# An expert stage in 35 blocks of 256 rows in place of 19 blocks of 512

## The chip, the cores and the metric

The kernel runs on one core of one Trainium2 chip. The metric is device microseconds of one execution. A core has five queues that run in order and beside each other: TensorE (PE, with its weight loads as PEld), VectorE (DVE), ScalarE (ACT), GpSimd (POOL) and SyncE (SP), which issues most DMAs. They meet at semaphores only.

## What is computed

One layer of a perceiver on x of 128 x 32 rows of 512: cross attention over a context, self attention, and a mixture of four experts, each with a residual. The change touches the third part:

```python
logits = x @ router_w + router_b
probs = jax.nn.softmax(logits, axis=-1)
_, top2 = jax.lax.top_k(probs, 2)
...
for e in range(e_total):
    member = (top2 == e).any(-1)
    ...
    q = (xg @ wq[e] + bq[e]).reshape(b, s, h, hd)
    k = (xg @ wk[e] + bk[e]).reshape(b, s, h, hd)
    v = (xg @ wv[e] + bv[e]).reshape(b, s, h, hd)
    att = jnp.einsum('bqhd,bkhd->bhqk', q, k) * sm_scale
    att = jnp.where(validg[:, None, None, :], att, -1000000000.0)
    att = jax.nn.softmax(att, axis=-1)
    y = jnp.einsum('bhqk,bkhd->bqhd', att, v).reshape(b, s, d)
    y = y @ wo[e] + bo[e]
    out = out.at[bidx, order].add(wg[..., None] * y)
```

b is 128 sequences of 32 rows, and each row goes to two of four experts, so 8192 rows are attended within their sequence and expert.

## The kernel before

Four phases follow each other: norm_phase and cross_phase (to about 1430 us), self_phase with the router (to about 2015), moe_phase (to the end). The router sorts the rows by expert into a scratch tensor, and moe_phase walks over it in blocks of N = 512 rows, each with one expert. As an expert's rows need not fill its last block, there are TOK * 2 / N + EXPERTS - 1 = 19 blocks, which is 76 tiles of 128 rows, whatever the routing.

A matrix product keeps fp32 precision by three passes: weights and rows are each split into a high part, which ScalarE rounds (`w_hi` line 2477, `rows_hi` 2526, `output_hi` 2549), and a low part, which GpSimd or VectorE subtracts (`w_lo` 2155, `output_lo` 2185, `rows_lo` 2702); `product` (2233) runs high x high, high x low and low x high for each quarter of the 512 inputs, twelve matmuls, in two halves of six.

TensorE's order is written out by hand. `body` (2390) of block s handles the four tiles of block s in slots and between them the products of block s + 1. A tile's slot: four groups of transposes of the exponentials (`turn`, all through the one PSUM bank bank_t, copied out by ScalarE three times and by VectorE the fourth time in `turned`), the scores of the next tile (`scores`), the attention sums (`sums`, bank_o), their transposes (`turn_sums`) and, between these, eight half products from the list ORDER (keys k, queries q, values v, output projection o) on two alternating banks bank_k. Lines 2437 and 2438 put the next tile's scores behind the fourth transposes. In a block's last slot the rows of block s + 2 are transposed (`turn_rows`) into xt, of which there is one.

VectorE's order (`body` 2775): the fourth copy, then four times `shift` (a maximum and an addition per group of heads, which ScalarE's `exps` follow), `normalise` and `output` of the tile, `total_of`, and `add_bias` (2749) of an older tile towards the end of a slot, on rows that GpSimd has gathered (`rows_in` 2163). GpSimd adds the product to them and scatters them (`rows_out` 2173). ScalarE's order (`body` 2578): copies, `result` (the product out of its bank), `keys`, `queries`, `values`, exponentials, and the conversions of the weights of later blocks, at most two in a row. SP (2097): `load_w` and the loads of rows, codes and values, each behind the semaphore that frees its buffer. Values pass through DRAM (`store_v`, `load_v`) to be shifted by half a tile.

## Time and profile before

| | us |
|---|---|
| median of 3 runs (3476.71 to 3477.79) | 3477.05 |
| profiled execution, own time | 3473.06 |
| its span, first to last instruction | 3471.3 |

| engine | busy us of the span | share |
|---|---|---|
| PE | 3182.8 | 92% |
| PEld | 2511.2 | 72% |
| DVE | 1991.7 | 57% |
| ACT | 1492.2 | 43% |
| POOL | 1345.5 | 39% |

Busy time of a matmul is from its start to a modelled end, and matmuls overlap, so a price of TensorE is best taken as the distance from one start to the next. Weight loads run beside matmuls. A row of a timeline joins neighbouring instructions of one kind: start, length of the joined piece, engine, line, operation, names and shape, count, and in brackets the idle time ahead and who ended it.

### The profile page before, as it was taken

To read this page: it belongs to the slowest core of one execution; us is meant where nothing else is said; L and a number is where in the kernel's file an instruction comes from. 1 tells how busy PE (TensorE), PEld (TensorE's weight loads), DVE (VectorE), ACT (ScalarE), POOL (GpSimd) and SP (SyncE) were. 2 spreads that over 40 slices of the span, in tenths; PEclk is the share of its full clock that TensorE was granted. 3 is DMA by queue.
4 is the path that set the end of the run, shared out by engine and by line. 5 is a ranking of instruction groups with operands and counts; after the bars stand their busy time and mean duration, and the time that the engine had idled before them with its cause. 6 is when DMAs were issued, how large, how long until landed. Compare 5 with 4: busy or idle time off the path is not lost. (4 is left out here: it accounts for less than half of the span.)

```text
span 3471.3 us, 100880 instructions
## 1 busy us (share of the span) xinstructions
PE 3182.8 (92%) x40545; PEld 2511.2 (72%) x40545; DVE 1991.7 (57%) x3880; ACT 1492.2 (43%) x3031; POOL 1345.5 (39%) x1140
## 2 busy tenths in 40 slices
PE   8609999999999999599999759999999999999996
PEld 6507777777777777378778647788777888778885
DVE  5105444455454554266665516777777777777674
ACT  3204544544454454222222125555555555555542
POOL 1002222222222222355564434554545545455453
PEclk9859999999999999699999879999999999999997
DMA  4491112121111211212311244454444444444431
GB/s 157 180 385 58 59 55 60 54 65 56 56 59 54 65 56 43 82 55 76 111 67 64 83 148 132 157 169 140 149 145 141 159 149 151 159 151 155 157 109 46
DMA packets 262642, 383.31 MB, mean 110 GB/s; under 512 B 85219, under 2 KB 150884, under 8 KB 251878
## 3 DMA queue, kind: packets, MB, share of 16 engines
q1 hardware_dynamic: 222182, 276.36, 24.6%
q0 software_dynamic: 17280, 51.41, 4.1%
q10 hardware_dynamic: 22912, 51.72, 3.9%
q8 instruction: 199, 3.26, 0.4%
q14 instruction: 69, 0.57, 0.1%
HBM read 263.31 MB, written 122.36 MB: 111 GB/s over the span
## 5 line engine op out<-in xcount | busy, mean ns | idle before, releaser
L2240 PE MATMUL e_bank_k<-e_xt,e_w 128*128 128x512 f32 x1824 | 496.9, 411 | 2.4 <-ACT e_kt L2511 2.4
L2160 POOL TENSOR_TENSOR e_w<-e_raw,e_w 128x1024 fp32r<-128x1024 f32 x152 | 366.9, 2437 | 156.2 <-ACT e_w L2480 155.8
L628 PE MATMUL c_bank_k<-c_cth,c_wk 128*128 128x512 f32 x1536 | 415.0, 412 | 0.8 <-DVE c_vend L921 0.8
L628 PE MATMUL c_bank_k<-c_wv,c_cth 128*128 128x512 f32 x1536 | 414.3, 411 | 0.0
L789 ACT ACTIVATE c_probs<-c_bank_s,c_negmax 128x257 f32<-128x257 f32 x512 | 236.8, 473 | 332.6 <-DVE c_negmax L875 240.3
L2240 PEld LDWEIGHTS e_bank_k<-e_xt,e_w 128*128 128x128 f32 x1824 | 324.1, 190 | 75.8 <-issue 9.6
L869 DVE COPY c_v<-c_bank_k 128x512 f32<-128x512 f32 x256 | 177.0, 691 | 292.3 <-PE c_bank_k L628 290.3
L628 PEld LDWEIGHTS c_bank_k<-c_cth,c_wk 128*128 128x128 f32 x1536 | 271.4, 190 | 81.5 <-issue 26.2
L628 PEld LDWEIGHTS c_bank_k<-c_wv,c_cth 128*128 128x128 f32 x1536 | 269.8, 189 | 80.8 <-issue 26.0
L2538 ACT ACTIVATE e_ex<-e_ex 128x512 f32<-128x512 f32 x304 | 190.0, 630 | 248.0 <-DVE e_ex L2715 247.1
L2179 POOL TENSOR_TENSOR e_y<-e_y,e_x 128x512 f32<-128x512 f32 x76 | 97.7, 1285 | 449.4 <-DVE e_x L2754 255.3
L578 POOL TENSOR_TENSOR c_tail<-c_vl,c_probs 128x128 f32<-128x128 f32 x128 | 52.2, 408 | 553.7 <-ACT c_probs L789 553.7
L2240 PE MATMUL e_bank_k<-e_w,e_oth 128*128 128x512 f32 x912 | 247.5, 415 | 6.6 <-POOL e_oth L2187 6.6
L561 POOL TENSOR_TENSOR c_cth<-c_ct,c_cth 128x1024 fp32r<-128x1024 f32 x64 | 152.9, 2388 | 239.4 <-ACT c_cth L771 239.4
L660 PE MATMUL c_bank_t<-c_ident,c_probs 128*128 128x128 f32 x1024 | 154.4, 274 | 92.1 <-ACT c_probs L789 90.8
L2240 PE MATMUL e_bank_k<-e_w,e_xt 128*128 128x512 f32 x912 | 236.0, 405 | 0.0
L776 ACT ACTIVATE c_kt<-c_bank_k,c_bias 128x512 f32<-128x512 f32 x256 | 176.5, 690 | 136.7 <-PE c_bank_k L628 135.9
L2713 DVE TENSOR_REDUCE e_negmax<-e_bank_s 128x4 f32<-128x512 f32 x304 | 207.3, 682 | 28.4 <-PE e_bank_s L2331 28.4
L660 PEld LDWEIGHTS c_bank_t<-c_ident,c_probs 128*128 128x128 f32 x1024 | 127.7, 141 | 127.4 <-ACT c_probs L789 91.4
L2715 DVE TENSOR_TENSOR e_ex<-e_bank_s,e_negmax 128x512 f32<-128x512 f32 x304 | 210.1, 691 | 10.5
L2343 PE MATMUL e_bank_t<-e_ident,e_ex 128*128 128x128 f32 x1216 | 184.5, 275 | 24.2 <-ACT e_pt L2547 24.2
L2343 PEld LDWEIGHTS e_bank_t<-e_ident,e_ex 128*128 128x128 f32 x1216 | 148.2, 141 | 74.9 <-issue 37.1
(255 smaller groups left out, 6044.8 us busy)
## 6 DMA issues: line engine op xcount, KB each, us to landing
e_raw<-w SPq DMA_DIRECT2D x76, 1024.0 KB, 6.1
e_vw<-values_scratch SPq DMA_DIRECT2D x152, 256.0 KB, 4.1
rows_scratch<-c_pad ACTq DMA_DIRECT2D x4, 9520.0 KB, 32.1
c_ct<-ctx_t SPq DMA_DIRECT2D x128, 256.0 KB, 3.2
e_xr<-rows_scratch SPq DMA_DIRECT2D x19, 1024.0 KB, 6.0
values_scratch<-e_vs SPq DMA_DIRECT2D x76, 256.0 KB, 2.0
n_x<-x SPq DMA_DIRECT2D x8, 1024.0 KB, 5.3
q_scratch<-n_qt ACTq DMA_DIRECT2D x8, 1024.0 KB, 4.5
```

The lines of the kernel that those rows point to most:

```text
L561: nc.gpsimd.tensor_tensor(cth[b][1][:], ct[b][:], cth[b][0][:].bitcast(F32), ALU.subtract).then_inc(s_ct_lo, 1)
L628: last = nc.tensor.matmul(bank_k[k][:], lhs, rhs, start=(c == 0 and q == 0), stop=(c == CC - 1 and q == 2))
L660: last = nc.tensor.transpose(bank_t[:, r * P:(r + 1) * P], probs[j % 2][:, r, u * P:(u + 1) * P], ident[:])
L776: nc.scalar.activation(kt[b][:, g, :, 0:LM], bank_k[k][:].rearrange("p (s k) -> p s k", s=PAIR), ACT.Identity, bias=bias[:, 1, g:g + 1]).t ...
L789: nc.scalar.activation(probs[b][:, r, :], bank_s[r][:, 0:LK], ACT.Exp, bias=negmax[b][:, r:r + 1], accum_out=total[b][:, r:r + 1]).then_in ...
L869: nc.vector.tensor_copy(v[b][:, s, u, :], bank_k[k][:]).then_inc(s_k_free[k], 1)
L2160: nc.gpsimd.tensor_tensor(w[m][1][:, c], raw[RAW[m]][:, c], w[m][0][:, c].bitcast(F32), ALU.subtract).then_inc(s_w_split, 1)
L2240: last = nc.tensor.matmul(bank_k[bank][:], lhs, rhs, start=(c == 0 and q == 0), stop=(c == C - 1 and q == 2))
L2343: last = nc.tensor.transpose(bank_t[:, g * P:(g + 1) * P], ex[:, r, g, :], ident[:])
L2538: nc.scalar.activation(ex[:, r], ex[:, r], ACT.Exp, scale=scale).then_inc(s_exp, 1)
L2713: nc.vector.tensor_reduce(negmax[:, r, :], bank, X, ALU.max, negate=True).then_inc(s_max, 1)
L2715: nc.vector.tensor_tensor(ex[:, r], bank, bc_last(negmax[:, r, :], P), ALU.add).then_inc(s_shift, 1)
```

## The change

A block has NB = 256 rows, two tiles (TB); BLOCKS = 35, so 70 tiles. raw, bias_qk and bo get more buffers (raw one per matrix in place of two in all). A keys or queries product covers two groups of 128 outputs with 256 rows each: a half is twelve matmuls with 256 moving columns (c over four quarters, three passes) in place of six with 512; v and o products are as they were. All loops are unrolled with tables of when each bank is used. The products of the first block are split on VectorE (`w0_lo`) and no longer on GpSimd. The order on every queue is new. Of the diff, constants and the new orders:

```diff
-SUPS = TOK * 2 // N + EXPERTS - 1
-MTILES = SUPS * SUP
-ROWS = SUPS * N
+NB = 2 * P
+TB = NB // P
+BLOCKS = TOK * 2 // NB + EXPERTS - 1
+MTILES = BLOCKS * TB
+ROWS = BLOCKS * NB
...
+    ORDER = (("k", 0), ("k", 1), ("q", 0), ("v", 0), ("o", 0), ("q", 1), ("v", 1), ("o", 1))
...
+                    g = 2 * i + part
+                    for c in range(C):
+                        for q, (a, d) in enumerate(PASSES):
+                            last = nc.tensor.matmul(bank_k[bank][:, part * NB:(part + 1) * NB],
+                                                    w[m][a][:, c, g * P:(g + 1) * P], xt[d][:, c, :],
+                                                    start=(c == 0 and q == 0), stop=(c == C - 1 and q == 2))
...
+            def scores(s, j):
...
+                elif s < LAST:
+                    for i in range(2):
+                        wait_free(pe, chunk_at[s, ("k", i)])
...
+            for s in range(BLOCKS):
+                n = s + 1
+                load_bo(e[s], s)
+                if n <= LAST:
+                    load_set(e[n], at[n], n)
+                if s + 2 <= LAST:
+                    load_w(e[s + 2], s + 2, VQ)
+                    load_bias_qk(e[s + 2], s + 2)
+                if s + 3 <= LAST:
+                    e.append(expert(s + 3))
+                    at.append(first_row(s + 3))
+                if n <= LAST:
+                    store_v(n, 0)
+                if s + 3 <= LAST:
+                    load_w(e[s + 3], s + 3, KQ)
+                if s + 2 <= LAST:
+                    load_codes(at[s + 2], s + 2)
+                load_v(s, 1)
+                if n <= LAST:
+                    load_w(e[n], n, OQ)
+                    store_v(n, 1)
+                if s + 3 <= LAST:
+                    load_w(e[s + 3], s + 3, QQ)
+                if n <= LAST:
+                    load_v(n, 0)
+                if s + 3 <= LAST:
+                    load_rows(at[s + 3], s + 3)
...
+            for s in range(BLOCKS):
+                more = s + 2 <= LAST
+                if s > 0:
+                    output_lo(s * TB - 1)
+                    rows_out(s - 1, 0)
+                if more:
+                    for k in range(2):
+                        w_lo(s + 2, KQ, k)
+                output_lo(s * TB)
+                for k in range(2):
+                    w_lo(s, OQ, k)
+                if s > 0:
+                    rows_out(s - 1, 1)
+                else:
                     pool.wait_ge(s_zero_out, 32)
+                if more:
+                    for k in range(2):
+                        w_lo(s + 2, QQ, k)
+                rows_in(s, 0)
+                rows_in(s, 1)
+                if more:
+                    for k in range(2):
+                        w_lo(s + 2, VQ, k)
...
+                half("k", 0, 0)
+                turn(s, 0, 0)
+                half("k", 0, 1)
+                turn(s, 0, 1)
+                half("k", 1, 0)
+                turn(s, 0, 2)
+                half("k", 1, 1)
+                turn(s, 0, 3)
+                scores(s, 1)
+                half("q", 0, 0)
+                half("q", 0, 1)
+                sums(s, 0)
+                half("v", 0, 0)
+                turn_sums(s, 0)
+                half("v", 0, 1)
+                if going:
+                    turn_codes(n)
+                half("o", 0, 0)
+                half("o", 0, 1)
+                turn(s, 1, 0)
+                half("q", 1, 0)
+                turn(s, 1, 1)
+                half("q", 1, 1)
+                turn(s, 1, 2)
+                half("v", 1, 0)
+                turn(s, 1, 3)
+                if going:
+                    scores(n, 0)
+                half("v", 1, 1)
+                if s + 2 <= LAST:
+                    turn_rows(s + 2, 0)
+                sums(s, 1)
+                if s + 2 <= LAST:
+                    turn_rows(s + 2, 1)
+                half("o", 1, 0)
+                turn_sums(s, 1)
+                half("o", 1, 1)
...
+            for s in range(BLOCKS):
+                n = s + 1
+                going = s < LAST
+                more = s + 2 <= LAST
+                if s > 0:
+                    result(s - 1, 0)
+                turned(s, 0, 0)
+                if s > 0:
+                    output_hi(s - 1, 1)
+                turned(s, 0, 1)
+                if going:
+                    keys(n, 0)
+                turned(s, 0, 2)
+                if going:
+                    keys(n, 1)
+                if more:
+                    w_hi(s + 2, KQ, 0)
+                    w_hi(s + 2, KQ, 1)
+                exp(s * TB + 1, 0)
+                exp(s * TB + 1, 1)
+                if going:
+                    queries(n, 0)
+                exp(s * TB + 1, 2)
+                exp(s * TB + 1, 3)
+                if going:
+                    values(n, 0)
+                output_hi(s, 0)
+                if s > 0:
+                    result(s - 1, 1)
+                turned(s, 1, 0)
+                w_hi(s, OQ, 0)
+                turned(s, 1, 1)
+                if going:
+                    queries(n, 1)
+                w_hi(s, OQ, 1)
+                turned(s, 1, 2)
+                if more:
+                    w_hi(s + 2, QQ, 0)
+                if going:
+                    values(n, 1)
+                if more:
+                    rows_hi(s + 2, 0)
+                if going:
+                    exp(n * TB, 0)
+                    exp(n * TB, 1)
+                if more:
+                    rows_hi(s + 2, 1)
+                if going:
+                    exp(n * TB, 2)
+                    exp(n * TB, 3)
+                if more:
+                    w_hi(s + 2, QQ, 1)
+                    w_hi(s + 2, VQ, 0)
+                    w_hi(s + 2, VQ, 1)
...
+            for s in range(BLOCKS):
+                n = s + 1
+                going = s < LAST
+                more = s + 2 <= LAST
+                if s > 0:
+                    for j in range(TB):
+                        add_bias(s - 1, j)
+                turned(s, 0, HG - 1)
+                for r in range(HG):
+                    shift(s * TB + 1, r)
+                    if r == 1:
+                        normalise(s, 0)
+                output(s, 0)
+                for r in range(HG):
+                    total_of(s * TB + 1, r)
+                if going:
+                    edges(n)
+                    codes(n)
+                settings(s)
+                turned(s, 1, HG - 1)
+                if going:
+                    shift(n * TB, 0)
+                if more:
+                    rows_lo(s + 2, 0)
+                if going:
+                    shift(n * TB, 1)
+                normalise(s, 1)
+                if more:
+                    rows_lo(s + 2, 1)
+                if going:
+                    shift(n * TB, 2)
+                output(s, 1)
+                if going:
+                    shift(n * TB, 3)
                     for r in range(HG):
+                        total_of(n * TB, r)
```

In that order of listing these are the block loops of SyncE, GpSimd, TensorE, ScalarE and VectorE; n is s + 1, `going` is s < LAST, `more` is s + 2 <= LAST. The router writes tables for 35 blocks in place of 19, with steps of 256 rows.

## Rows read from the trace of the kernel before

**Rows 1.** Busy time by stretch: PE, PEld, DVE, ACT, POOL (count), clock, DMA share, GB/s

```profile
2600.00:2900.00 300.00, 295.10 (x3513) 240.06 (x3512) 218.53 (x338) 157.65 (x264) 157.48 (x100) 1.00 0.45 148
```

**Rows 2.** TensorE's timeline, one tile: start, length, engine, line, names, count [idle before]

```profile
2395.10 0.63 PE L2343 MATMUL e_bank_t<-e_ident,e_ex 128*128 128x128 f32 x4 [0.65 <-ACT e_pt L2547]
...
2410.50 0.60 PE L2343 MATMUL e_bank_t<-e_ident,e_ex 128*128 128x128 f32 x4
...
2410.85 1.64 PE L2240 MATMUL e_bank_k<-e_xt,e_w 128*128 128x512 f32 x6
...
2416.01 0.60 PE L2343 MATMUL e_bank_t<-e_ident,e_ex 128*128 128x128 f32 x4
...
2416.54 0.42 PE L2322 MATMUL e_bank_s<-e_codes_k,e_codes_q 26*64 26x512 bf16 x8
...
2417.87 1.67 PE L2240 MATMUL e_bank_k<-e_xt,e_w 128*128 128x512 f32 x6
...
2419.47 2.06 PE L2356 MATMUL e_bank_o<-e_vw,e_pt 128*64 128x32 f32 x64
...
2421.46 3.07 PE L2240 MATMUL e_bank_k<-e_w,e_xt 128*128 128x512 f32 x12
...
2424.36 0.60 PE L2365 MATMUL e_bank_o<-e_ident,e_on 128*128 128x128 f32 x4
```

**Rows 3.** TensorE's timeline: first products, and first scores of blocks 0 and 18, a late tile

```profile
2035.65 24.03 PE L2240 MATMUL e_bank_k<-e_xt,e_w 128*128 128x512 f32 x96
...
2078.69 0.65 PE L2322 MATMUL e_bank_s<-e_codes_k,e_codes_q 26*64 26x512 bf16 x8
...
3379.90 0.42 PE L2322 MATMUL e_bank_s<-e_codes_k,e_codes_q 26*64 26x512 bf16 x8
...
3410.47 0.42 PE L2322 MATMUL e_bank_s<-e_codes_k,e_codes_q 26*64 26x512 bf16 x8
```

**Rows 4.** Weight loads in the timeline, router's products of four columns

```profile
1896.24 0.97 PEld L1355 LDWEIGHTS a_bank_s<-r_rw,r_xt 128*128 128x128 f32 x8
```

**Rows 5.** VectorE's timeline, a late add_bias and the pairs behind it

```profile
2431.18 5.11 DVE L2754 SCALAR_TENSOR_TENSOR e_x<-e_bo,e_wt,e_x 128x512 f32<-128x512 f32 x1
...
2436.81 0.67 DVE L2713 TENSOR_REDUCE e_negmax<-e_bank_s 128x4 f32<-128x512 f32 x1
...
2437.51 0.69 DVE L2715 TENSOR_TENSOR e_ex<-e_bank_s,e_negmax 128x512 f32<-128x512 f32 x1
...
2438.12 0.68 DVE L2713 TENSOR_REDUCE e_negmax<-e_bank_s 128x4 f32<-128x512 f32 x1
```

**Rows 6.** ScalarE's timeline: keys, two conversions of weights, copies, an exponential

```profile
2378.76 0.69 ACT L2509 ACTIVATE e_kt<-e_bank_k,e_bias_qk 128x512 f32<-128x512 f32 x1
...
2379.33 0.30 ACT L2511 ACTIVATE e_kt<-e_bank_k,e_bias_qk 128x32 f32<-128x32 f32 x1
...
2392.46 2.01 ACT L2480 ACTIVATE e_w<-e_raw 128x1024 fp32r<-128x1024 f32 x2
...
2394.36 0.59 ACT L2547 ACTIVATE e_pt<-e_bank_t 128x512 f32<-128x512 f32 x1
...
2440.88 0.63 ACT L2538 ACTIVATE e_ex<-e_ex 128x512 f32<-128x512 f32 x1 [0.69 <-DVE e_ex L2715]
```

**Rows 7.** GpSimd's timeline: two weight splits, a sum and its scatter

```profile
2431.00 4.72 POOL L2160 TENSOR_TENSOR e_w<-e_raw,e_w 128x1024 fp32r<-128x1024 f32 x2
...
2436.43 1.29 POOL L2179 TENSOR_TENSOR e_y<-e_y,e_x 128x512 f32<-128x512 f32 x1 [0.70 <-DVE e_x L2754]
...
2438.55 1.03 POOL L2181 DMA_INDIRECT out<-e_y,e_put  x1 [0.83 <-POOL e_y L2179]
```

**Rows 8.** Instructions by tile, e_x: time to landing of its gathers

```profile
DMA to landing us min/median/max: 2.1/4.1/8.0
```

**Rows 9.** TensorE's timeline ahead of the first scores, two gaps

```profile
2074.72 0.66 PE L2287 MATMUL e_bank_t<-e_ident,e_xr 128*128 128x128 f32 x4 [3.35 <-DVE e_xt L2706]
...
2076.79 1.11 PE L2287 MATMUL e_bank_t<-e_ident,e_xr 128*128 128x128 f32 x4 [1.41 <-DVE e_xt L2706]
```

More of the change, by code:

```diff
@@ new lines, in moe_phase, with place_chunk, place @@
+    LAST = BLOCKS - 1
+    KW = HALO + 2 * NB + HALO
+    ORDER = (("k", 0), ("k", 1), ("q", 0), ("v", 0), ("o", 0), ("q", 1), ("v", 1), ("o", 1))
+    chunk_at = {}
+    t_at = {}
+    o_at = {}
+    split_at = {}
+    def place_chunk(s, what):
+        chunk_at[s, what] = (len(chunk_at) % 2, len(chunk_at) // 2)
+    def place(table, key):
+        table[key] = len(table)
+    for kind in "kqv":
+        for i in range(2):
+            place_chunk(-1, (kind, i))
+    for n in range(2):
+        for i in range(2):
+            place(t_at, ("rows", n, i))
@@ new lines, in moe_phase @@
+    place(o_at, ("codes", 0))
+    for m in (KQ, QQ, VQ):
+        place(split_at, (1, m))
+    for s in range(BLOCKS):
+        for what in ORDER:
+            if (what[0] == "o" or s < LAST) and (s, what) != (0, ("o", 0)):
+                place_chunk(s, what)
+        for j in range(TB):
+            for r in range(HG):
+                place(t_at, ("turn", s, j, r))
+            place(o_at, ("sums", s, j))
+            place(o_at, ("turned", s, j))
+            if j == 0 and s < LAST:
+                place(o_at, ("codes", s + 1))
+        if s + 2 <= LAST:
+            for i in range(2):
+                place(t_at, ("rows", s + 2, i))
+            place(split_at, (s + 2, KQ))
+        place(split_at, (s, OQ))
+        if s + 2 <= LAST:
+            place(split_at, (s + 2, QQ))
+            place(split_at, (s + 2, VQ))
@@ L2228, in _, with weights @@
             output_lo(MTILES - 1)
-            rows_out(LAST, SUP - 1, 0, (0, 6 + 8 * LAST + 2))
+            rows_out(LAST, 0)
+            rows_out(LAST, 1)
         @block.tensor
         def _(pe):
-            def product(bank, u, part, pairs):
-                if part == 0:
-                    need(pe, s_k_free[bank], u)
-                for c in (0, 1) if part == 0 else (2, 3):
-                    for q, (a, d) in enumerate(PASSES):
-                        lhs, rhs = pairs(c, a, d)
-                        last = nc.tensor.matmul(bank_k[bank][:], lhs, rhs, start=(c == 0 and q == 0),
-                                                stop=(c == C - 1 and q == 2))
+            def weights(n, m, k):
+                if n == 0 and m != OQ:
+                    pe.wait_ge(s_w0_split, 2 * (KQ, QQ, VQ).index(m) + k + 1)
+                else:
+                    pe.wait_ge(s_w_split, 2 * split_at[n, m] + k + 1)
@@ L2305, in scores, with turn_codes @@
[L2305 to L2317 removed]
+            def turn_codes(n):
+                pe.wait_ge(s_mk_in, 128 * n + 128)
+                due(pe, s_o_free, o_at["codes", n])
+                for t in range(TB):
+                    nc.tensor.transpose(bank_o[:, t * P:(t + 1) * P], wide(mk[:, t]), ident[:])
+                nc.tensor.transpose(bank_o[:, NB:NB + 2 * HALO], wide(mk[0:2 * HALO, TB]),
+                                    ident[0:2 * HALO, 0:2 * HALO]).then_inc(s_o, 1)
@@ L2385, in _ @@
-            for c in range(C):
-                turn_rows(4 + c if c < 3 else 2, 1, c)
+            for i in range(2):
+                turn_rows(0, i)
+            for kind in "kq":
+                for i in range(2):
+                    for part in range(2):
+                        chunk(-1, (kind, i), part)
+            turn_codes(0)
+            for i in range(2):
+                for part in range(2):
+                    chunk(-1, ("v", i), part)
+            for i in range(2):
+                turn_rows(1, i)
@@ new lines, in _ @@
+            rows_hi(0, 0)
+            w0_hi(KQ, 0)
+            rows_hi(0, 1)
+            w0_hi(KQ, 1)
+            w0_hi(QQ, 0)
+            keys(0, 0)
+            w0_hi(QQ, 1)
+            keys(0, 1)
+            w0_hi(VQ, 0)
+            w0_hi(VQ, 1)
+            queries(0, 0)
+            queries(0, 1)
+            for k in range(2):
+                w_hi(1, KQ, k)
+            values(0, 0)
+            values(0, 1)
+            for i in range(2):
+                rows_hi(1, i)
+            for k in range(2):
+                w_hi(1, QQ, k)
@@ new lines, in _ @@
+            for r in range(HG):
+                exp(0, r)
+            for k in range(2):
+                w_hi(1, VQ, k)
+            for s in range(BLOCKS):
+                n = s + 1
+                going = s < LAST
[50 more added lines that the diff above has]
+                    w_hi(s + 2, VQ, 1)
@@ L2656, in _ @@
+            output_hi(LAST, 1)
+            result(LAST, 0)
+            result(LAST, 1)
         @block.vector
```

1019 lines of the change are left out of this document (361 added, 658 removed).

## The prediction, before the change was run

> **What bounds the kernel now.** The first view is the busy time by stretch [rows 1]. From 2600 to 2900 us, the middle of the expert stage, TensorE is busy for 295.1 of 300 us at the full granted clock, VectorE for 218.5, ScalarE for 157.7, GpSimd for 157.5. The stage is bound by TensorE, and the other four queues have room on average. The second view is TensorE's timeline, from which I take prices as distances between starts [rows 2]: four transposes 0.35 us (2410.50 to 2410.85); a half product of six matmuls 1.45 (twelve from 2421.46 to 2424.36 in 2.90); scores 1.33, and 1.86 from the start of the transposes ahead of them to their end (2416.01 to 2417.87); sums of a tile 1.99. Where ScalarE's copy out of bank_t is late, the next transposes start 0.15 behind it (2395.10 against a copy that ends at 2394.95) [rows 2, 6]. Third, the scores: those of block 0 start at 2078.69 and those of block 18 at 3379.90 [rows 3], so a block of four tiles takes 1301.2/18 = 72.3 us and a tile 18.07. From the scores of the last tile but one (3410.47) to the end of the span are 60.8 us.
>
> **What the change removes and adds.** 76 tiles become 70; at 18.07 each that alone is 108 us less. Weights are fetched, converted and split per block, so 76 matrices become 140. Per block of two tiles ScalarE still converts eight half matrices, about 1.0 us each (two in 2.01) [rows 6], and GpSimd still splits eight, 2.36 each [rows 7]. For GpSimd that makes 8 x 2.4, two products' splits at 1.3, two sums at 1.3 with 0.8 and 1.0 behind them, and two gathers at 1.0: 30 us of every block. That is hidden only while a block takes longer. SP issues 64 more loads of 1 MB; the DMA share in the stretch is 0.45 [rows 1], and twice the weights over a block of about 40 us leave it under 0.8, so I cost them at nothing; without that cover the first to be late would be load_v(s, 1), which SP now issues behind store_v, load_w and eight code loads. I count about 2 us of slack there. The extra columns in the router's tables (35 instead of 19) are below 1 us in all.
>
> **The unknown price: a product of 256 columns.** Keys and queries run twelve matmuls of 256 columns where they ran six of 512, each with its own weight load. No row has that shape. From below: eight loads of 128x128 with next to no columns behind them take 0.97 us, 0.11 apart [rows 4]. From above: a 512-column matmul takes 0.242 (2.90/12), of which 0.029 is more than 512 columns at 2.4 GHz; if that part is fixed, 256 columns cost 0.107 + 0.029 = 0.136. I take 0.12, half the 512-column price, to which the shape is nearest: a half then stays at 1.45. If loads could not run beside matmuls at all it would be 0.21; that is a rival below. The Trainium skill (TensorE: Matmul & The Clock Gate, Back-to-back issue gap) lists 262 cycles for 256 columns, an estimate of 0.109; with it the block below would be 0.8 us shorter and the whole 27 us.
>
> **TensorE's own work per new block**: 16 halves 23.2, eight groups of transposes 2.8, two scores 3.0, two sums 4.0, two transposes of sums 0.7, rows 0.7, codes 0.35: 34.8 us. If nothing else bound, 34 blocks would save a lot. The order on the other queues decides whether it can.
>
> **The loop that I find.** bank_t is single: the second transposes of a block wait until ScalarE has copied out the first (`turned(s, 0, 0)`). In the new order ScalarE does that copy only behind exp 3 of the tile, three conversions (`w_hi` Q1, V0, V1) and `result`. In the old order no conversion stood there, and there were eight halves after the scores where there are now six with only short pieces between. I follow one turn, 0 being the end of scores(n, 0):
> A. VectorE: a pair of max and add takes 1.31 (2436.81 to 2438.12) [rows 5]. Pair 0 ends at 1.3. `rows_lo` 0 waits for v11 (1.45), its transposes (0.6) and ScalarE's copy (0.6): 2.7 to 3.3. Pair 1 to 4.6. The second copy of rows stands behind exp 1 on ScalarE: 5.9; `normalise` fits in that wait; `rows_lo` 1 to 6.5. Pair 2 to 7.8, `output` to 8.4; exp 3 can start 1.4 behind the start of pair 3 and ends at 10.4 (0.6) [rows 6]. Three conversions 13.4, `result` 14.0, copy and release 0.75: second transposes at 14.75. TensorE itself would be there at 10.9, so it stands 3.9 us.
> B. Two groups of transposes and two halves, 3.6: 18.35. Then scores(s, 1) would follow "directly", but it waits for `keys` of the product just made: 0.2 to arrive, two wide and two narrow activations (0.69 for 512 and 0.30 for 32 columns [rows 6], so about 0.48 for 256; overlapped 1.2 in all), 0.1 back: 19.85, a second stall of 1.0. This wait is new: in the old order the keys of the block were long done. Scores 21.2, two halves 24.1, sums and arrival 26.2.
> C. `normalise` 0.6 and pairs 2 and 3 (2.6) and `output` 0.75, for which `turn_codes` now waits on bank_o: 30.15; codes 30.5; two halves 33.4; two transposes and two halves 37.0; `queries` and a conversion of O stand ahead of the third copy: 39.8; last transposes and scores 1.86: 41.65.
> So a block takes about 41.7 us, 34.8 of it TensorE's.
> A second loop ties with it. `w_lo` Q1 on GpSimd follows that late conversion (11.5 to 13.9), and behind it are queued both `rows_in`: issues at 14.1 and 15.3, landing 4.1 later by the median [rows 8], at 18.2 and 19.4. `add_bias` of both tiles now stands at the head of VectorE's block, in front of `turned(s, 0, 3)`, for which the sums wait. GpSimd meanwhile splits V0 and V1 and the product, 16.5 to 22.6. An add_bias of 0.74 took 5.11 beside two splits of 4.72 [rows 5, 7], as it reads two tiles of SBUF. If it waits for all three: 23.2, the second 23.9, copy 24.5, two pairs 27.1 where loop one has 26.2: 42.6 us. If it slips between them, loop one holds. I take 42.1, the middle.
>
> **The sum.** Start: 96 of the old 144 products of block 0 take 24.0 us from 2035.65 on, so all take 36, and the scores start at 2078.69 [rows 3]. Half the products (18) and two turns of rows instead of four (4 us of 8) bring that to 2057; VectorE's splits in place of GpSimd's let them begin some 4 us earlier: 2053, an estimate, give or take 7. Then 34 x 42.1 = 1431 to the scores of block 34, whose two tiles have no products of a next block, like the last two before: 61. Together 3545 us of span. The profiled execution lies 1.8 above its span (3473.06 against 3471.3), and the median of the runs shown 4.0 above that: **3551 us**, 2.1% slower. With 0.111 to 0.136 a matmul (72 of the 96 lie on the loop: -0.65 to +1.15 us) a block takes 41.0 to 43.75; with the start that is 3507 to 3614, the range of this forecast alone.
>
> **Rivals.**
> 1. TensorE stays the bound, faster (0.16). The wait for the second transposes is gone if exp 3 and the conversions end 4 us earlier than I sum. For it: none of the queues is full on average [rows 1], and work per tile falls to 17.4. Against it: every step in A is an in-order step with its own row. At 34.8 us of work plus the 2 to 3 us that a block now loses to short waits, 37 us: 2053 + 1258 + 61 + 6 = 3378. The sign turns at 39.9 us a block, so the loop would have to be 1.8 us shorter than my lower reading, or 1.1 shorter than with the cheapest product.
> 2. The clock falls in each block (0.14). The stall in A is a gap of 3.9 us with little before and behind it. In the prologue a gap of 3.35 was followed by transposes at the full clock (0.66), and after the next gap of 1.41 they took 1.11, half speed [rows 9]. If k10, k11 and the transposes beside them run at half clock, a block takes 2.9 us more: 45.0, 3650; every second block: 3600. The Trainium skill (TensorE: Matmul & The Clock Gate, HAM oscillation) warns of just such loops, in which a wait between bursts throttles each turn anew; no row of the steady stretch has such a gap, so none shows it there.
> 3. Weight loads don't hide behind 256 columns (0.04): 0.21 a matmul, 72 x 0.09 = 6.5 us more a block: 48.6, 3772. Against it: loads and matmuls of the transposes, 128 columns each, already go 0.09 to 0.11 apart.
> 4. The loop is near 39.9 and the gain of six tiles just pays for it (0.05): 3470 to 3484.
> That the scores follow the fourth transposes directly is no change of its own by the listing: lines 2437 and 2438 already do so. I give it no term but the wait on `keys`.
>
> **How the numbers follow.** Forecast 0.61, rivals 0.16, 0.14, 0.04, 0.05. A measurement of this kernel tells about 0.2% (7 us) from no change. Faster 0.16, within 0.2% 0.05, slower 0.79. Leaving out rivals 1 and 3 (0.20) the range is 3470 to 3650.
>
> **What would show it.** In the new trace: scores(n, 0) of successive blocks 42 us apart; second transposes of each block released by ScalarE's copy, some 4 us of idle ahead of them; scores(s, 1) released by `keys`, 1 us; `turn_codes` released by `output`; an e_x add_bias that lasts several us at the head of VectorE's block; half products of twelve matmuls in 1.45; TensorE's busy share near 0.84. A block under 40 us, or second transposes without a wait, would make the prediction wrong; slow k1 halves would be rival 2.

## The result and the profile after

The changed kernel takes **3602.19 us** (median of 4 runs, 3596.5 to 3607.78) where the kernel before takes 3476.88 (3475.56 to 3477.79): ratio 1.0361, 95% interval 1.0343 to 1.0379. It is 125 us slower; the forecast was 3551, 74 us slower. The profiled execution has a span of 3597.9 us, and by the terms of the sum:

| term of the span | predicted us | measured us |
|---|---|---|
| to the first scores | 2053 | 2051.1 |
| 34 blocks to the scores of block 34 | 1431 (42.1 each) | 1490.3 (43.83 each) |
| tail behind them | 61 | 56.5 |
| span | 3545 | 3597.9 |

The miss lies in the block; the two other terms took 6 us of it back. The 34 blocks are not alike: the first, with no output of an earlier block to finish, takes 33.3 us, and the other 33 take 44.15 in the mean. The two ends of the middle term, TensorE's timeline of the changed kernel (they answer to [rows 3]):

```profile
2051.14 0.42 PE L2308 MATMUL e_bank_s<-e_codes_k,e_codes_q 26*64 26x512 bf16 x8
...
3541.43 0.42 PE L2308 MATMUL e_bank_s<-e_codes_k,e_codes_q 26*64 26x512 bf16 x8
```

Busy time by stretch, the changed kernel, columns as in [rows 1]: the same 300 us, then three single blocks, each from its second transposes to those of the next block, and two pieces at the head of the block that follows the last one.

```profile
2600.00:2900.00 300.00, 259.52 (x3174) 226.90 (x3173) 173.00 (x303) 164.58 (x291) 194.23 (x110) 0.97 0.52 176
...
2453.27:2501.03 47.76, 41.18 (x467) 36.22 (x468) 25.70 (x44) 23.97 (x43) 28.39 (x17) 0.89 0.48 165
2676.71:2719.59 42.88, 36.68 (x467) 31.89 (x468) 25.54 (x44) 23.85 (x43) 28.44 (x17) 1.00 0.55 183
2763.33:2807.28 43.95, 38.17 (x467) 33.48 (x468) 24.85 (x44) 23.86 (x43) 28.43 (x17) 0.96 0.53 180
...
2807.28:2810.15 2.87, 2.87 (x17) 2.87 (x17) 0.00 (x0) 2.06 (x6) 2.54 (x3) 0.61 0.84 257
2810.15:2812.60 2.45, 2.45 (x18) 2.45 (x18) 0.00 (x0) 0.60 (x1) 2.45 (x2) 0.76 0.99 392
```

TensorE is busy for 259.5 of 300 us instead of 295.1, and no other engine is nearer to full. The three blocks do the same work, and the third column from the end tells them apart: 42.88 us at a granted clock of 1.00, 43.95 at 0.96, 47.76 at 0.89 (the longest also has a wait of 1.50 ahead of its sums). Of the 33 blocks behind the first, taken from scores to scores, 5 ran at full clock, 22 are of the middle kind and 6 had 0.92 or less. TensorE's timeline from the last half product ahead of the stall to the next block's scores shows where the clock goes:

```profile
2800.36 1.59 PE L2247 MATMUL e_bank_k<-e_xt,e_w 128*128 128x256 f32 x12
2801.78 0.60 PE L2328 MATMUL e_bank_t<-e_ident,e_ex 128*128 128x128 f32 x4
2802.14 1.66 PE L2247 MATMUL e_bank_k<-e_xt,e_w 128*128 128x256 f32 x12
2807.28 0.63 PE L2328 MATMUL e_bank_t<-e_ident,e_ex 128*128 128x128 f32 x4 [3.49 <-ACT e_pt L2500]
2807.66 2.69 PE L2247 MATMUL e_bank_k<-e_xt,e_w 128*128 128x256 f32 x12
2810.15 1.06 PE L2328 MATMUL e_bank_t<-e_ident,e_ex 128*128 128x128 f32 x4
2810.86 1.90 PE L2247 MATMUL e_bank_k<-e_xt,e_w 128*128 128x256 f32 x12
2812.60 0.60 PE L2328 MATMUL e_bank_t<-e_ident,e_ex 128*128 128x128 f32 x4
2814.09 0.42 PE L2308 MATMUL e_bank_s<-e_codes_k,e_codes_q 26*64 26x512 bf16 x8 [0.89 <-issue]
...
2818.45 2.06 PE L2340 MATMUL e_bank_o<-e_vw,e_pt 128*64 128x32 f32 x64
...
2824.64 0.41 PE L2288 MATMUL e_bank_o<-e_ident,e_mk 128*128 128x128 f32 x2 [0.70 <-DVE e_ot L2681]
...
2834.68 0.63 PE L2328 MATMUL e_bank_t<-e_ident,e_ex 128*128 128x128 f32 x4 [0.62 <-ACT e_pt L2500]
```

The second transposes stand 3.49 us for ScalarE's copy of the first. They still run fast (0.63), but in the half product behind them the clock drops from 2.4 to 1.2 GHz: that half lasts 2.49 us from start to start (2807.66 to 2810.15) where the half ahead of the stall lasts 1.42, the next transposes take 1.06, and full speed returns within the half product behind them. The granted clock of the two pieces is 0.61 and 0.76 (view above). The other three waits are short: 0.89 for `keys`, 0.70 for `output`, 0.62 for a copy. What ScalarE does in the gap, its timeline:

```profile
2802.61 0.63 ACT L2494 ACTIVATE e_ex<-e_ex 128x512 f32<-128x512 f32 x1 [1.29 <-DVE e_ex L2653]
2803.14 2.93 ACT L2437 ACTIVATE e_w<-e_raw 128x1024 fp32r<-128x1024 f32 x3
2805.99 0.67 ACT L2445 ACTIVATE e_y<-e_bank_k,e_wt 128x512 f32<-128x512 f32 x1
2806.55 0.58 ACT L2500 ACTIVATE e_pt<-e_bank_t 128x512 f32<-128x512 f32 x1
```

Fourth exponential, three conversions, `result`, and only then the copy. In a block at full clock the last event ahead of the sums lies on another path: the gathers and the bias step behind them. GpSimd's, VectorE's and TensorE's timelines of the block of 42.88 us, and the landing times of all 70 gathers (they answer to [rows 7], [rows 5] and [rows 8]):

```profile
2673.69 2.35 POOL L2165 TENSOR_TENSOR e_w<-e_raw,e_w 128x1024 fp32r<-128x1024 f32 x1 [6.24 <-ACT e_w L2437]
2676.19 1.05 POOL L2174 DMA_INDIRECT e_x<-out,e_put  x1
2677.54 1.01 POOL L2174 DMA_INDIRECT e_x<-out,e_put  x1 [0.31 <-issue]
2678.58 4.71 POOL L2165 TENSOR_TENSOR e_w<-e_raw,e_w 128x1024 fp32r<-128x1024 f32 x2
2683.25 1.28 POOL L2191 TENSOR_TENSOR e_oth<-e_ot,e_oth 128x512 fp32r<-128x512 f32 x1
```

```profile
2682.54 3.21 DVE L2689 SCALAR_TENSOR_TENSOR e_x<-e_bo,e_wt,e_x 128x512 f32<-128x512 f32 x2 [7.88 <-DMA e_x<-out,e_put]
2685.67 0.68 DVE L2666 COPY e_pt<-e_bank_t 128x512 f32<-128x512 f32 x1
...
2688.92 0.68 DVE L2672 TENSOR_TENSOR e_on<-e_bank_o,e_inv 128x512 f32<-128x512 f32 x1
```

```profile
2686.41 2.06 PE L2340 MATMUL e_bank_o<-e_vw,e_pt 128*64 128x32 f32 x64
```

```profile
DMA to landing us min/median/max: 2.1/6.3/7.7
```

The gather issued at 2676.19 lands at 2682.5. The two bias steps that follow take 3.21 us together: GpSimd's two splits and its product run without a pause to 2684.53, and VectorE is through 1.2 us later. The copy follows, and the sums start 0.06 us behind its end. Two pairs stand behind the copy as well, and `normalise` (2688.92) starts without a wait only when they are through, 0.45 us behind the end of the sums. At clock 0.96 the sums wait for the slowed queries instead (2818.45 above).

### The profile page after: what moved, and what is told of

It reads as the page before. It is cut to its first block and busy times, and to the rows that moved or that the text cites. A ratio compares the mean times of both kernels' runs of the same rounds, so it can differ in the third digit from the quotient of the medians.

```text
span 3597.9 us, 102907 instructions
## 1 busy us (share of the span) xinstructions
PE 3152.4 (88%) x40987; PEld 2570.2 (71%) x40987; DVE 1897.0 (53%) x3868; ACT 1599.9 (44%) x3285; POOL 1609.5 (45%) x1238
## 5 line engine op out<-in xcount | busy, mean ns | idle before, releaser
L2165 POOL TENSOR_TENSOR e_w<-e_raw,e_w 128x1024 fp32r<-128x1024 f32 x274 | 647.9, 2377 | 296.2 <-ACT e_w L2437 293.8
L2247 PE MATMUL e_bank_k<-e_xt,e_w 128*128 128x256 f32 x3360 | 494.6, 303 | 2.0 <-DVE e_xt L2644 1.9
L2247 PEld LDWEIGHTS e_bank_k<-e_xt,e_w 128*128 128x128 f32 x3360 | 454.8, 205 | 11.5 <-issue 6.2
L2494 ACT ACTIVATE e_ex<-e_ex 128x512 f32<-128x512 f32 x280 | 176.3, 630 | 370.0 <-DVE e_ex L2653 370.0
L2437 ACT ACTIVATE e_w<-e_raw 128x1024 fp32r<-128x1024 f32 x274 | 278.6, 1056 | 3.4 <-DMA e_raw<-w 3.4
L2328 PEld LDWEIGHTS e_bank_t<-e_ident,e_ex 128*128 128x128 f32 x1120 | 137.4, 150 | 180.8 <-issue 173.6
L2689 DVE SCALAR_TENSOR_TENSOR e_x<-e_bo,e_wt,e_x 128x512 f32<-128x512 f32 x70 | 107.8, 1575 | 267.6 <-DMA e_x<-out,e_put 267.6
L2265 PE MATMUL e_bank_k<-e_w,e_oth 128*128 128x512 f32 x840 | 225.7, 411 | 2.7 <-POOL e_oth L2191 2.7
L2651 DVE TENSOR_REDUCE e_negmax<-e_bank_s 128x4 f32<-128x512 f32 x280 | 190.7, 681 | 21.5 <-PE e_bank_s L2317 21.5
```

Source lines behind the costliest of these rows:

```text
L2165: nc.gpsimd.tensor_tensor(w[m][1][part], raw[m][part], w[m][0][part].bitcast(F32), ALU.subtract).then_inc(s_w_split, 1)
L2247: last = nc.tensor.matmul(bank_k[bank][:, part * NB:(part + 1) * NB], w[m][a][:, c, g * P:(g + 1) * P], xt[d][:, c, :], start=(c == 0 and ...
L2265: last = nc.tensor.matmul(bank_k[bank][:], lhs[a][:, c, cols], w[m][d][:, c, :], start=(c == 0 and q == 0), stop=(c == C - 1 and q == 2))
L2328: last = nc.tensor.transpose(bank_t[:, g * P:(g + 1) * P], ex[:, r, g, :], ident[:])
L2437: nc.scalar.activation(w[m][0][part], raw[m][part], ACT.Copy).then_inc(s_w_hi, 1)
L2494: nc.scalar.activation(ex[:, r], ex[:, r], ACT.Exp, scale=scale).then_inc(s_exp, 1)
```

## The experiments

Each run is set against runs of the kernel before on the same chip (3472.0 to 3476.9 us). "Block" is the distance from the scores of block 0 to those of block 34 over 34. The chips differ by some 5 us, so a difference between two rows of a few us is better read from the ratios and the blocks.

| kernel | us | ratio to before (95%) | block us |
|---|---|---|---|
| changed kernel | 3602.2 | 1.0361 (1.0343 to 1.0379) | 43.83 |
| conversions moved | 3465.6 | 0.9979 (0.9969 to 0.9988) | 39.84 |
| gap filled with work | 3568.6 | 1.0277 (1.0260 to 1.0294) | 42.91 |
| tile 1's scores later | 3598.8 | 1.0365 (1.0348 to 1.0383) | 43.70 |
| tile 0's scores later | 3605.1 | 1.0375 (1.0358 to 1.0393) | 44.05 |
| gathers earlier, bias later | 3818.2 | 1.0989 (1.0968 to 1.1011) | 50.33 |
| the same, gap filled | 3758.8 | 1.0815 (1.0797 to 1.0833) | 48.63 |
| gap filled, bias in mid-block | 3553.8 | 1.0233 (1.0216 to 1.0250) | 42.49 |
| conversions moved, tile 1's scores later | 3443.5 | 0.9910 (0.9891 to 0.9928) | 39.34 |
| all waits moved, gathers earlier | 3506.4 | 1.0093 (1.0072 to 1.0113) | 41.04 |
| all waits moved, gathers in place | 3383.3 | 0.9739 (0.9723 to 0.9755) | 37.36 |
| the same, bias in mid-block | 3376.4 | 0.9715 (0.9699 to 0.9731) | 37.24 |
| the same, tile 0's scores later | 3372.9 | 0.9715 (0.9699 to 0.9731) | 37.27 |

**1. The conversions moved.** ScalarE's program, end of the block, its conditions left out:

```diff
                 rows_hi(s + 2, 0)
+                w_hi(s + 2, QQ, 1)
                 exp(n * TB, 0)
+                w_hi(s + 2, VQ, 0)
                 exp(n * TB, 1)
                 rows_hi(s + 2, 1)
+                w_hi(s + 2, VQ, 1)
                 exp(n * TB, 2)
                 exp(n * TB, 3)
-                w_hi(s + 2, QQ, 1)
-                w_hi(s + 2, VQ, 0)
-                w_hi(s + 2, VQ, 1)
```

> ScalarE's last three conversions of a block (second half of Q's weights, both of V's) go from behind the fourth exponential to places between the evictions and exponentials ahead of it, where ScalarE waits for VectorE. Theory 1 (the block is bound by ScalarE's chain exponentials, conversions, copy of the first transposes, and the TensorE stall of 3.48 us that it makes also drops the clock): the copy comes 2.9 us earlier, the stall shrinks to about 0.6 us, the granted clock of a block stays at 1.00, and a block falls from 43.83 us in the mean to 42.87 - 2.9 = about 40.0, so 3602 - 34 x 3.9 = about 3470 us. Theory 2 (the stall binds, but the clock falls for another reason): 43.83 - 2.9 = 40.9 a block, about 3502 us, with the clock at 0.96 as now. Theory 3 (a second loop through GpSimd's gathers and VectorE's bias step is next and holds the block at about 42): about 3540 us.

Measured 3465.6 us, 137 less (133 by the ratios). Stretches of one block and TensorE's timeline at the former stall:

```profile
2741.20:2780.98 39.78, 36.59 (x468) 31.91 (x468) 25.77 (x45) 23.79 (x43) 28.38 (x17) 1.00 0.59 198
```

```profile
2780.98 0.63 PE L2328 MATMUL e_bank_t<-e_ident,e_ex 128*128 128x128 f32 x4 [0.87 <-ACT e_pt L2500]
```

The stall is 0.87 instead of 3.49, and the clock stays at 1.00 in 32 of the 33 blocks behind the first: theory 1. The gathers move with the conversion of Q that GpSimd waits for, so the second loop got shorter too. The edit alone turns a loss of 3.6% into 0.2% gain.

**2. The clock by itself.** TensorE's program; the half is started anew each time, so only its last result counts:

```diff
-                half("k", 0, 1)
+                half("k", 0, 1, 2)
...
-                    for c in range(C):
+                    for c in [c for _ in range(again + 1) for c in range(C)]:
```

> The second half product of each block's keys is computed three times instead of once, 24 products of 256 columns more (2.84 us by the rows after) in TensorE's gap of 3.48 us ahead of the second transposes, nothing else changed. Theory 1 (the gap drops the clock): the clock of a block stays at 1.00 and a block falls from 43.83 to 42.87 in spite of the added work, 3602 - 34 x 0.96 = about 3570 us. Theory 2 (the clock falls for another reason): 3602 us, no change, clock 0.96. Theory 3 (TensorE's amount of work sets the block): 3602 + 34 x 2.84 = about 3700 us.

Measured 3568.6 us, as theory 1 has it: 24 products more in each block and 33.6 us less. Timeline and stretch:

```profile
2787.89 4.50 PE L2247 MATMUL e_bank_k<-e_xt,e_w 128*128 128x256 f32 x36
2793.03 0.63 PE L2328 MATMUL e_bank_t<-e_ident,e_ex 128*128 128x128 f32 x4 [0.64 <-ACT e_pt L2500]
```

```profile
2793.03:2835.95 42.92, 39.52 (x491) 34.74 (x492) 25.53 (x44) 23.88 (x43) 28.45 (x17) 1.00 0.53 183
```

The copy comes no earlier; only the gap is gone, and with it the drop of the clock: none of the 33 blocks behind the first is below full clock now, where 28 were. Their mean falls from 44.15 to 43.10 us, so the drop costs 1.05 us a block. (The first block grows by 3.1 us, as the added products are not hidden there.) The Trainium skill (TensorE: Matmul & The Clock Gate, HAM oscillation) describes loops in which a wait in every turn throttles that turn's products anew; the trace agrees, with a granted clock of 1.00 in this block without the gap and 0.96 in most blocks with it.

**3. The place of the scores.** Two runs, each with one pair of lines exchanged in TensorE's program:

```diff
-                scores(s, 1)
                 half("q", 0, 0)
+                scores(s, 1)
```

> The second tile's scores go behind the first half product of the queries, so the wait of 0.9 us for ScalarE's eviction of the keys ahead of them is covered by 1.5 us of product. Theory 1 (TensorE's order bounds the middle of the block, the sums waiting for the queries' halves): 0.9 us a block less, 3602 - 31 = about 3571 us. Theory 2 (VectorE's chain of maxima behind these scores bounds it): they start 0.6 us later, 3602 + 20 = about 3622 us.

```diff
-                    scores(n, 0)
                 half("v", 1, 1)
+                    scores(n, 0)
```

> The first tile's scores go half a product further on again, behind the last half product of the values, as the preceding kernel's order had it. Theory 1 (the chain from these scores to the second transposes bounds the block): the half product of 1.5 us comes ahead of the chain, TensorE's gap grows from 3.48 to about 5.0 us, a block takes 1.5 us more and the clock falls in each: 3602 + 51 to 65 = about 3653 to 3667 us. Theory 2 (the place of these scores isn't on the loop): 3602 us.

Neither differs from the changed kernel by more than their intervals: 3598.8 and 3605.1 against 3602.2, ratios of 1.0365 and 1.0375 against 1.0361. For tile 1 both theories fell. Two blocks of that run, at different clocks:

```profile
2942.32:2985.20 42.88, 37.95 (x467) 33.27 (x468) 24.85 (x44) 23.88 (x43) 28.43 (x17) 0.96 0.53 178
3380.74:3423.62 42.88, 36.60 (x467) 31.86 (x468) 25.70 (x44) 23.88 (x43) 28.45 (x17) 1.00 0.55 184
```

In the first of them the wait for `keys` is gone and the slower clock costs nothing, yet the block stops at 42.88, as in the full-clock blocks of the changed kernel: something outside TensorE holds it there, and the bias step behind the gathers is the last event there (above); experiment 4 tests it. The edit does gain here, as the changed kernel's blocks at 0.96 take 43.95. But the clock fell further in other blocks: 14 of the 33 behind the first have 0.93 or less, where the changed kernel has 6, and they take 43.9 to 48.1 us. So the mean of the 33 is 44.00 against 44.15. Why the clock fell further is not shown. For tile 0 theory 2 held. VectorE's first pair and first subtraction of the rows, in the changed kernel and then with the scores later:

```profile
2792.67 0.69 DVE L2651 TENSOR_REDUCE e_negmax<-e_bank_s 128x4 f32<-128x512 f32 x1 [0.58 <-PE e_bank_s L2317]
2793.39 0.69 DVE L2653 TENSOR_TENSOR e_ex<-e_bank_s,e_negmax 128x512 f32<-128x512 f32 x1
2795.44 0.69 DVE L2644 TENSOR_TENSOR e_xt<-e_bank_t,e_xt 128x512 fp32r<-128x512 f32 x1 [1.35 <-ACT e_xt L2489]
```

```profile
2895.82 0.69 DVE L2651 TENSOR_REDUCE e_negmax<-e_bank_s 128x4 f32<-128x512 f32 x1 [1.99 <-PE e_bank_s L2317]
2896.55 0.69 DVE L2653 TENSOR_TENSOR e_ex<-e_bank_s,e_negmax 128x512 f32<-128x512 f32 x1
2897.16 0.69 DVE L2644 TENSOR_TENSOR e_xt<-e_bank_t,e_xt 128x512 fp32r<-128x512 f32 x1
```

The pair had 1.35 us to spare ahead of `rows_lo`, which waits for the same half product either way. From the fourth transposes (2790.72 and 2892.47) the subtraction starts 4.72 us on in the one and 4.69 in the other. The place of these scores is worth nothing here.

**4. The loop through the gathers.** GpSimd's and VectorE's programs, conditions left out:

```diff
                 w_lo(s + 2, QQ, 0)
-                w_lo(s + 2, QQ, 1)
                 rows_in(s, 0)
                 rows_in(s, 1)
+                w_lo(s + 2, QQ, 1)
...
-                add_bias(s - 1, 0)
-                add_bias(s - 1, 1)
                 turned(s, 0, HG - 1)
                 for r in range(HG):
                     shift(s * TB + 1, r)
                     if r == 1:
                         normalise(s, 0)
+                    if r < TB:
+                        add_bias(s - 1, r)
```

> GpSimd issues the two gathers of output rows ahead of the split of Q's second half instead of behind it, and VectorE adds the bias behind the first two maximum-and-subtract pairs of the second tile instead of ahead of its copy of the fourth transposes. Theory 1 (the loop through the gathers holds only the blocks that run at full clock, at 42.87 us; a block at clock 0.96 is held by TensorE's slowed products, its sums starting 1.5 us behind that copy): blocks at 0.96 stay at 43.95, the few at 1.00 come to about 42, the sum falls by 0 to 10 us: 3592 to 3602 us. Theory 2 (the gathers hold every block): 34 x 1 us less, about 3568 us.

> The same move of gathers and bias, together with the second half product of the keys three times (24 products of 256 columns more per block), which held the clock at 1.00 and gave 42.92 us a block and 3568.6 us. Theory 1 (at full clock the loop through the gathers holds the block at 42.9, and the loop of exponentials and conversions next to it needs 41.7): 34 x 1.2 us less, about 3528 us. Theory 2 (the gathers are hidden at full clock too): 3569 us.

All four theories fell: 3818.2 and 3758.8 us. VectorE's timeline in the first of the two, then GpSimd's:

```profile
2821.86 0.74 DVE L2690 SCALAR_TENSOR_TENSOR e_x<-e_bo,e_wt,e_x 128x512 f32<-128x512 f32 x1
...
2825.61 0.69 DVE L2673 TENSOR_TENSOR e_on<-e_bank_o,e_inv 128x512 f32<-128x512 f32 x1 [1.68 <-PE e_bank_o L2341]
2826.21 4.96 DVE L2690 SCALAR_TENSOR_TENSOR e_x<-e_bo,e_wt,e_x 128x512 f32<-128x512 f32 x1
```

```profile
2825.92 4.69 POOL L2165 TENSOR_TENSOR e_w<-e_raw,e_w 128x1024 fp32r<-128x1024 f32 x2
```

The bias step takes 0.74 us alone and 4.96 beside two splits of K, and in its new place it stands between `normalise` and the pairs, so the second tile's exponentials and `output` wait. TensorE's wait for that `output` ahead of `turn_codes` is 5.58 us there instead of 0.70, and the granted clock of the stage falls from 0.96 to 0.90. The move swapped a step that cost about half a microsecond for one of five. The question was then put with the bias step in mid-block, where VectorE waits 6.3 us, and GpSimd's addition and scatter of tile 0 directly ahead of those of tile 1, the gathers left in place (VectorE's part):

```diff
-                add_bias(s - 1, 0)
-                add_bias(s - 1, 1)
                 turned(s, 0, HG - 1)
...
                 settings(s)
+                add_bias(s - 1, 0)
+                add_bias(s - 1, 1)
                 turned(s, 1, HG - 1)
```

> The keys' second half product three times again (clock held at 1.00; 42.92 us a block and 3568.6 us with that alone), and VectorE's bias step moved from the head of its block, ahead of the copy of the fourth transposes, to the place in mid-block where it waits 6.3 us for TensorE; GpSimd's first addition and scatter go with it, directly ahead of the second. The gathers stay behind both splits of Q. Theory 1 (the loop through the gathers and this bias step holds the full-clock block, and the loop next to it, of exponentials and conversions, is shorter by the 0.5 to 0.6 us by which the normalisation starts behind the end of the sums): 3569 - 34 x 0.55 = about 3550 us. Theory 2 (the bias step only fills time that VectorE has): 3569 us. Theory 3 (VectorE's bias step is locked out by GpSimd's splits in its new place too, as it was behind the first two pairs): slower, 3600 us or more.

Measured 3553.8 us, 14.8 less than with the gap filled alone, 0.44 a block: theory 1. `normalise` of the first tile now waits for the sums, VectorE's timeline:

```profile
2799.43 0.69 DVE L2672 TENSOR_TENSOR e_on<-e_bank_o,e_inv 128x512 f32<-128x512 f32 x1 [2.34 <-PE e_bank_o L2340]
```

The bias behind the gathers held the full-clock block, by that little; without it the next loop is 42.4 us long. GpSimd's addition and scatter moved with it, so the run does not part the two.

**5. From loop to loop.**

> The conversions moved as in the run that gave 3465.6 us, and the second tile's scores behind the first half product of the queries, which alone gave 3598.8 against 3602.2 us. Theory 1 (with the stall gone TensorE's order holds the block, 39.78 us of which 0.90 is the wait for the keys): now that edit is worth its 0.90 us: 3466 - 31 = about 3435 us. Theory 2 (VectorE's chain behind these scores holds the block): no gain, 3466 us or up to 20 more.

Measured 3443.5 us: 22 of the 31. The edit that was worth nothing in experiment 3 pays once the conversions are out of the way: most blocks take 38.82 us instead of 39.78. The rest is lost in 7 of the 33 blocks behind the first, which have a clock of 0.96 (1 without the edit) and take 40.6 to 42.2.

All four remaining waits were then moved, and the gathers too. The edits that are new here, those of ScalarE and VectorE, conditions left out:

```diff
-                result(s - 1, 0)
                 turned(s, 0, 0)
+                exp(s * TB, 3)
+                result(s - 1, 0)
...
-                exp(n * TB, 3)
...
-                w_hi(s, OQ, 1)
                 turned(s, 1, 2)
+                w_hi(s, OQ, 1)
...
+                    if r == 2:
+                        output(s, 0)
-                output(s, 0)
```

> All four waits that TensorE still has in a block of the kernel with the conversions moved (0.87 + 0.90 + 0.70 + 0.62 = 3.09 of 39.78 us): the conversions moved; the copy of a tile's first transposes ahead of its fourth exponential and of the scaled result; the second tile's scores behind the first half product of the queries; the output's bias ahead of the fourth pair; the second conversion of the output's weights behind the copy of the third transposes; the gathers ahead of the split of Q's second half. Theory 1 (TensorE is then the bound, 36.7 us of its own a block): 3466 - 34 x 3.0 = about 3363 us, under the kernel of before (3473). Theory 2 (VectorE's chain of a block, with the bias step behind the gathers, takes over at 38 to 39): 3405 to 3440 us.

> The kernel with all four waits of TensorE moved away (3506.4 us) with the gathers put back behind the second split of Q. Theory 1 (what cost it 63 us against the kernel of 3443.5 us is the gathers: GpSimd waits for the scatter's landing ahead of them, its three splits then run without a pause, and VectorE's bias step is locked out for 8.4 us): now TensorE is the bound, 36.7 us of its own a block and little waiting: 3443 - 34 x 2.2 = about 3370 us. Theory 2 (the other edits cost it): 3480 to 3510 us.

> The same, and VectorE's bias step in mid-block, with GpSimd's first addition and scatter directly ahead of the second. Theory 1 (the bias step at the head of VectorE's block, 3.3 us in front of the copy of the fourth transposes, still holds the block where TensorE needs less than 38 us): 20 to 40 us below the kernel without this move, 3340 to 3360 us. Theory 2 (it is covered by TensorE's products): the same time as without. Theory 3 (GpSimd, with both scatters and gathers behind each other, becomes late with the splits): slower, 3400 us or more.

> The kernel that gave 3376.4 us, with the first tile's scores half a product further on again, behind the last half product of the values. Theory 1 (TensorE is the bound and VectorE's first pair has 1.4 us to spare ahead of the subtraction of the rows, so the place of these scores is worth nothing here either): 3376 us, within 7. Theory 2 (with the other waits gone, the pairs are the next thing to be late, and a start 1.5 us later costs most of itself): 34 x 1 us more, about 3410 us.

With the gathers ahead of the split: 3506.4 us, worse than without these edits; both theories fell. VectorE's timeline there:

```profile
2839.45 8.43 DVE L2690 SCALAR_TENSOR_TENSOR e_x<-e_bo,e_wt,e_x 128x512 f32<-128x512 f32 x2 [0.35 <-DMA e_x<-out,e_put]
2847.80 0.68 DVE L2667 COPY e_pt<-e_bank_t 128x512 f32<-128x512 f32 x1
```

With the gathers back behind it, 3383.3, theory 1: that one line is worth 123 us. The clock goes with it: 27 of the 33 blocks behind the first are below full clock with the gathers ahead, 5 with them back. With the bias in mid-block 3376.4, 7 less where theory 1 had 20 to 40 and theory 2 nothing. One of its shorter blocks and the last wait in it:

```profile
2790.08:2826.62 36.54, 36.22 (x467) 32.10 (x468) 26.71 (x45) 23.65 (x43) 28.15 (x17) 1.00 0.64 217
```

```profile
2815.81 2.06 PE L2340 MATMUL e_bank_o<-e_vw,e_pt 128*64 128x32 f32 x64 [0.24 <-DMA e_vw<-values_scratch]
```

TensorE is the bound again (36.22 of 36.54 us, and 1172 of the 1200 us from 2100 to 3300), and this kernel is 2.85% faster than the one before: the blocks of 256 rows pay once the order of the other queues fits them. What TensorE waits for now and then is `load_v` (29 waits, 17.4 us of those 1200), so the mean block is 37.24. With tile 0's scores half a product further on it is the same, 3372.9, theory 1: at this bound too their place is worth nothing.

## Why the prediction was right or wrong

**Right in direction, and in the chain up to the stall.** The measured 3602 lies in the forecast's own range, 3507 to 3614, though near its upper end, and only because the first block and the tail came out 13 us short of the sum. From the end of scores(n, 0), where VectorE's first maximum starts at 2792.67, to the second transposes at 2807.28 are 14.61 us; 14.75 was predicted, step by step, and the stall is 3.49 for 3.9. Experiment 1 shows that the conversions make it. A half of 256 columns takes 1.42 to 1.53 (0.118 to 0.127 a product, 0.12 taken), the wait for `keys` 0.89 for 1.0, the start and the tail came within 2 and 5 us. The estimate of 0.109 worked out from the Trainium skill (TensorE: Matmul & The Clock Gate, Back-to-back issue gap) is below what the halves show.

**The step that failed is the block of 42.1 us**, at 43.83: 34 x 1.73 = 59 us. The sum took 34 equal blocks; the first is 8.8 us shorter than 42.1, which hides part of the miss by luck, and the other 33 are 2.05 longer. That excess has two parts.
- The clock, 1.05 us (experiment 2). The prediction saw it and kept it apart as rival 2 at 0.14, with 45.0 us. The evidence was there: in [rows 9] the transposes directly behind a gap of 3.35 ran fast and the next ones, 2 us on, at half speed, and the forecast itself had a stall of 3.9. A consequence of the forecast was treated as its alternative. Its price was too high as well: 2.9 assumed that everything up to the scores runs slow, while in the block shown one half is slow (2.49), then one group of transposes and part of the next half. And part of what it cost was free, since at full clock the gathers hold the block. That the rival's price for every second block, 3600 us, is near the measured 3602 is luck: 28 of 33 blocks lost clock, each at about a third of its price.
- The loops at full clock, 1.0 us: 43.10 in the mean of the kernel with the gap filled and 42.88 in the full-clock block shown, where 42.1 was taken, the middle between loop one and the 42.6 of a bias step that waits for all three of GpSimd's instructions. It does wait for all three: in the block whose scores end at 2792.67 GpSimd's product would end at 22.6 by the prediction and the copy at 24.5; they end at 22.4 and 24.2. The longer branch had come out of the rows, and the middle was taken. That the gathers land 6.3 us behind their issue, not 4.1 as in [rows 8], should change nothing, as GpSimd's run ends later still.

Loop one without clock and gathers is 42.4 (the kernel with the gap filled and the bias in mid-block) and not 41.7, so taking the gathers away gives back only 0.44. Part C was too short; its waits for `output` and for the copy were in the sum. TensorE's timeline of that kernel, in a block whose first maximum starts at 2773.13:

```profile
2804.06 3.06 PE L2265 MATMUL e_bank_k<-e_w,e_oth 128*128 128x512 f32 x12
2806.96 0.60 PE L2328 MATMUL e_bank_t<-e_ident,e_ex 128*128 128x128 f32 x4
...
2810.95 0.60 PE L2328 MATMUL e_bank_t<-e_ident,e_ex 128*128 128x128 f32 x4
```

`output` ends at 30.24 (30.15 predicted). The two halves behind the codes start at 30.93 (30.5), the two transposes and two halves behind them take 3.99 us (3.6), and the block ends at 42.38 (41.65). The terms too small are the codes with their wait, 0.69 us for 0.35, and the halves with the transposes.

**TensorE's own work** was put at 34.8; the kernel that it bounds needs 36.2. Rival 1's block of 37 us is near what the order of the last kernels gives, 37.24, though with more work and less waiting than it had.

**The scores.** That the place of the scores has "no term but the wait on `keys`" held: experiment 3's two exchanges, and the last run at TensorE's bound, change nothing beyond the intervals.

**Not settled:** what the gathers' later landing comes from, and why the clock falls further with tile 1's scores later; the first two runs of experiment 4 change two things at once, and only the trace, not a run of its own, puts their loss down to the bias step's place.

## What to carry to other kernels

When a forecast contains a gap on TensorE in every turn of a loop, price the clock behind that gap as part of the forecast, by what such a gap did elsewhere in the trace. When a tile shape changes, write out the in-order position of each conversion, copy and gather on the helper queues again: the same blocks of 256 rows cost 3.6% with one order and gained 2.85% with another, and the averages of the engines showed neither. An edit that is worth nothing can be hidden behind a second loop of nearly the same length, or by a clock that falls further; test it again when the loop and the gap are gone.

## What the runs showed of the hardware

- A VectorE step with two inputs in SBUF was held up not by one GpSimd instruction but by a run of them: 0.74 us alone, 4.96 beside two splits of 4.69 together, and 8.43 for two such steps beside three splits and a product's. The Trainium skill (SBUF — State Buffer, Who interferes with whom) calls the shared ports an exclusive lock, held for a whole instruction; the traces agree that the later one is kept out, and here for several instructions in a row.
- Gaps of 3.48 us cost TensorE its clock in most turns (28 of the 33 blocks behind the first, most at 0.96); with four gaps of 0.62 to 0.90 a block, 32 of 33 blocks had clock 1.00.
- Putting the gathers ahead of a split of 2.4 us made GpSimd wait for the scatter's landing (1.95 and 2.96 us in a block of each of two kernels) and cost 123 us in one of them.
